# Cross scores copied out of PSUM by ScalarE, their maximum subtracted by GpSimd in SBUF, exponentials one tile later

## The edit

ScalarE copies each bank of scores from PSUM to the SBUF tile, and a bank is free once it is copied. VectorE takes the maximum of all 16 heads in one instruction from SBUF, and GpSimd subtracts it there in place. The exponential waits for GpSimd. In the list of steps `ce` of tile n-1 moves behind `cs` of tile n, and so does `cn` of tile n-1, which stood ahead of it.

```diff
         for n in range(NT + 3):
-            if 1 <= n <= NT:
-                add("cn", l, n - 1)
             tick()
             if n < NT:
                 add("cs", l, n)
+            if 1 <= n <= NT:
+                add("ce", l, n - 1)
+                add("cn", l, n - 1)
             if n >= 3:
...
             if 2 <= n < NT + 2:
                 add("ct", l, n - 2)
-            if n < NT:
-                add("ce", l, n)
             tick()
...
-                    ps, before = banks.take("cs", l, n, half, free=("dve_cs", l, n, half))
+                    ps, before = banks.take("cs", l, n, half, free=("act_cs", l, n, half))
...
+            def cs(l, n):
+                P = P_of(JX(l, n))
+                on.wait_ge(*at(*turned(JX(l, n) - 3)))
+                on.wait_ge(*at("dve_eg", 11))
+                for half in range(2):
+                    on.wait_ge(*at("pe_cs", l, n, half))
+                    act.copy(P[:, 512 * half:512 * half + 512], banks.at("cs", l, n, half)[:, :]).then_inc(up("act_cs", l, n, half), 1)
+
             def ce(l, n):
                 P = P_of(JX(l, n))
-                on.wait_ge(*at("dve_cs", l, n, 1))
+                on.wait_ge(*at("pool_cs", l, n))
...
             def cs(l, n):
-                P, x = P_of(JX(l, n)), n % 3
-                for half in range(2):
-                    hs = slice(8 * half, 8 * half + 8)
-                    v = banks.at("cs", l, n, half)[:, :].rearrange("p (h k) -> p h k", h=8)
-                    on.wait_ge(*at("pe_cs", l, n, half))
-                    dve.tensor_reduce(cmx[:, x, hs], v, AX.X, ALU.max).then_inc(up("dve_cr", l, n, half), 1)
-                    on.wait_ge(*at("dve_cr", l, n, half))
-                    on.wait_ge(*at(*turned(JX(l, n) - 3)))
-                    s = dve.tensor_tensor(P[:, 512 * half:512 * half + 512].rearrange("p (h k) -> p h k", h=8), v,
-                                          cmx[:, x, hs].unsqueeze(2).to_broadcast([128, 8, NCTX]), ALU.subtract)
-                    s.then_inc(up("dve_cs", l, n, half), 1)
+                P3, x = P_of(JX(l, n)).rearrange("p (h k) -> p h k", h=NH), n % 3
+                on.wait_ge(*at("act_cs", l, n, 1))
+                dve.tensor_reduce(cmx[:, x, :], P3, AX.X, ALU.max).then_inc(up("dve_cr", l, n), 1)
...
+            def cs(l, n):
+                P3, x = P_of(JX(l, n)).rearrange("p (h k) -> p h k", h=NH), n % 3
+                on.wait_ge(*at("dve_cr", l, n))
+                pool.tensor_tensor(P3, P3, cmx[:, x, :].unsqueeze(2).to_broadcast([128, NH, NCTX]), ALU.subtract).then_inc(up("pool_cs", l, n), 1)
```

More of the change, by code:

```diff
@@ L1109, in scalar @@
             do = dict(begin=begin, kv=kv, tn_x=tn_x, u=u, eg_a=eg_a, eg_b=eg_b, og_s=og_s, og_g=og_g, og_p=og_p, c0=c0, h0=h0, sw=sw,
-                      wv=wv, vt=vt, ce=ce, ct=ct, ln_b=ln_b, h_b=h_b, lb_g=lb_g, ln_d=ln_d, q1_a=q1_a, q1_b=q1_b, q1_d=q1_d,
+                      wv=wv, vt=vt, cs=cs, ce=ce, ct=ct, ln_b=ln_b, h_b=h_b, lb_g=lb_g, ln_d=ln_d, q1_a=q1_a, q1_b=q1_b, q1_d=q1_d,
                       q1_f=q1_f, w=w, v=v, sc=sc, tu=tu, va=va, gh=gh, cm=cm, ff1=ff1, lb_a=lb_a, lb_b=lb_b, lb_c=lb_c)
@@ L1579, in nm @@
                     pool.tensor_tensor(P4[:, a, :, :], P4[:, a, :, :], r, ALU.mult).then_inc(up("pool_nm", l, u, a), 1)
-            do = dict(begin=begin, tn_x=tn_x, u=u, eg_a=eg_a, og_p=og_p, wm=wm, wv=wv, sm_a=sm_a, cn=cn, ln_c=ln_c, ln_d=ln_d, h_c=h_c,
+            do = dict(begin=begin, tn_x=tn_x, u=u, eg_a=eg_a, og_p=og_p, wm=wm, wv=wv, sm_a=sm_a, cs=cs, cn=cn, ln_c=ln_c, ln_d=ln_d, h_c=h_c,
                       h_d=h_d, q1_h=q1_h, nm=nm)
```

## The program it belongs to

```python
def _mha(s, t, kv_w, q_w, o_w, o_b, mask):      # cross: s = context, t = normed tokens
    ...
    scores = jnp.einsum('bhqd,bhkd->bhqk', q, k) * D ** (-0.5)
    scores = jnp.where(mask[:, None] == 0, jnp.float32(-1000000000.0), scores)
    attn = jax.nn.softmax(scores, axis=-1)
    o = jnp.einsum('bhqk,bhkd->bhqd', attn, v)
    ...
def step(t, p):
    tn = _ln(t, norm_g, norm_b)
    t = _mha(tn, tn, skv, sq, sow, sob, tgt_mask) + t
    tn = _ln(t, norm_g, norm_b)
    t = _mha(src, tn, ckv, cq, cow, cob, src_mask) + t
    tn = _ln(t, pg, pb)
    t = t + (jax.nn.relu(tn @ w1 + b1) @ w2 + b2)
```

## The kernel as it stood

| | before |
|---|---|
| time, median of 3 | 3181.61 us (3177.66 to 3183.95) |
| the profiled execution's own time | 3183.78 us |
| its span in the trace | 3182.0 us |
| TensorE busy (matmul) | 2973.1 us, 93% |
| VectorE busy | 2301.0 us, 72% |
| ScalarE busy | 1922.8 us, 60% |
| GpSimd busy | 1208.0 us, 38% |
| mean granted TensorE clock | 0.978 |
| chain that ended last | PE 64%, DVE 25%, ACT 8%, issue 2% |

### One profiled run, no edit

One profiled execution on the slowest core, in us unless ns is written; L12 is line 12 of the kernel. 1 busy time (PEld: TensorE's weight loads), 2 busy tenths in 40 slices (PEclk: granted clock), 3 DMA queues, 4 the chain that ended last, 5 costly groups with the idle time before them and its releaser, 6 DMA issues.

```text
span 3182.0 us, 51616 instructions
## 1 busy us (share of the span) xinstructions
PE 2973.1 (93%) x18426; PEld 2241.7 (70%) x18426; DVE 2301.0 (72%) x6995; ACT 1922.8 (60%) x5395; POOL 1208.0 (38%) x1053
## 2 busy tenths in 40 slices
PE   6778999999999998999999999999999999999997
PEld 2666777676777776777676777777777676777675
DVE  3987776786766786766786766686766686776687
ACT  3336777546777546777545777645776645776643
POOL 1434444243444233444233444333444333444321
PEclk7889999999999999999999999999999999999999
DMA  2000000000000000000000000000000000000000
GB/s 67 27 1 28 1 1 1 28 1 29 1 1 1 22 8 29 1 1 1 22 8 29 1 1 1 22 8 28 2 1 1 22 8 18 12 1 1 1 14 14
DMA packets 17839, 36.82 MB, mean 12 GB/s; under 512 B 1904, under 2 KB 8816, under 8 KB 17456
## 3 DMA queue, kind: packets, MB, share of 16 engines
q1 hardware_dynamic: 17584, 33.53, 3.2%
HBM read 32.47 MB, written 1.05 MB: 11 GB/s over the span
## 4 chain that ended last, share of the span: by engine, by line
PE 64%; DVE 25%; ACT 8%; issue 2%; POOL 0%; DMA 0%; SPq 0%; DVEq 0%; POOLq 0%
PE ps L797 11%; PE ps L779 10%; PE ps L537 8%; PE ps L539 8%; PE ps L538 8%; PE ps L808 5%; ACT work L1066 3%; PE ps L680 3%; DVE work L1249 3%; DVE cmx L1246 3%; PE ps L850 3%; PE ps L841 2%; DVE csum L1256 2%; DVE lnbuf L1319 2%; DVE big_lo L1430 2%
## 5 line engine op out<-in xcount | busy, mean ns | idle before, releaser
L1579 POOL TENSOR_TENSOR work<-work,rden 128x512 f32<-128x512 f32 x768 | 782.5, 1040 | 892.7 <-DVE rden L1406 892.5
L1066 ACT ACTIVATE work<-work,nmx 128x256 f32<-128x256 f32 x1536 | 762.4, 497 | 376.2 <-DVE nmx L1400 376.2
L1400 DVE CUSTOM_DVE_ANT_0 work<-ps,maskb,rowscale 128x256 f32<-128x256 f32 x1536 | 651.2, 481 | 1.8 <-PE ps L539 0.3
L537 PE MATMUL ps<-big_hi,tn_hi 128*128 128x512 f32 x992 | 459.5, 463 | 27.1 <-DVE big_lo L1381 14.4
L797 PE MATMUL ps<-pt,vals 128*64 128x256 f32 x3072 | 430.4, 392 | 26.6 <-ACT pt L1072 20.5
L1410 DVE COPY pt<-ps 128x512 f32<-128x512 f32 x384 | 264.2, 688 | 240.4 <-PE ps L779 240.4
L779 PEld LDWEIGHTS ps<-ident,work 128*128 128x128 f32 x3072 | 330.7, 141 | 138.8 <-issue 115.0
L1381 DVE TENSOR_TENSOR big_lo<-ps,big_hi 128x512 fp32r<-128x512 f32 x384 | 248.2, 686 | 247.4 <-ACT big_hi L1052 247.4
L779 PE MATMUL ps<-ident,work 128*128 128x128 f32 x3072 | 418.9, 279 | 0.0
L539 PE MATMUL ps<-big_hi,tn_lo 128*128 128x512 f32 x992 | 395.9, 399 | 0.0
L538 PE MATMUL ps<-big_lo,tn_hi 128*128 128x512 f32 x992 | 391.7, 395 | 0.0
(11 more groups left out here) (218 smaller groups left out, 5165.4 us busy)
## 6 DMA issues: line engine op xcount, KB each, us to landing
stage<-in_wv SPq DMA_DIRECT2D x6, 512.0 KB, 6.9
wo<-in_wo SPq DMA_DIRECT2D x6, 512.0 KB, 3.8
stage<-in_cqT SPq DMA_DIRECT2D x6, 512.0 KB, 4.6
stage<-in_co SPq DMA_DIRECT2D x6, 512.0 KB, 6.5
stage<-in_w SPq DMA_DIRECT2D x12, 256.0 KB, 2.8
stage<-in_wqT SPq DMA_DIRECT2D x5, 512.0 KB, 5.1
stage<-in_wkT SPq DMA_DIRECT2D x5, 512.0 KB, 5.9
stage<-in_mask SPq DMA_DIRECT2D x8, 256.0 KB, 2.7
```

What stands on the lines that cost most here:

```text
L537: pe.matmul(o, l[0], r[0], start=True, stop=False)
L1066: e = act.activation(P4[:, a, h, :], P4[:, a, h, :], ACT.Exp, bias=nmx[:, x, c:c + 1], scale=-1.0, accum_out=den[:, x, c:c + 1])
L1400: k = dve.tensor_tensor_reduce(P4[:, a, h, :], ps[:, 256 * h:256 * h + 256], maskb[:, n, :], rowscale[:, n:n + 1], BIG, ALU.add, ALU.min, ...
L1579: pool.tensor_tensor(P4[:, a, :, :], P4[:, a, :, :], r, ALU.mult).then_inc(up("pool_nm", l, u, a), 1)
```

## Timing with the edit

New time over old: 1.0121, so slower.

The changed kernel takes 3220.46 us (median of 4 runs, 3218.12 to 3222.01) where the kernel before takes 3181.55 us: 38.9 us more, a ratio of 1.0121 with a 95% interval of 1.0108 to 1.0133. The forecast was 3162 us and faster. The span of the profiled execution grew from 3182.0 to 3220.2 us. TensorE's granted clock, as a mean over the span, went from 0.978 to 0.976; as an estimate from these two and the spans, that is about 7 us at most.

What follows compares the result with a forecast made beforehand. The prediction took VectorE and TensorE to bind the cross stages together. It summed 12 + 18 - 11 = 19 us saved, about 3162 us, 8 times in 10 between 3120 and 3205 us.

Steps and rivals of the forecast that it cites:

- get back 30 us: Cross stages: TensorE's idle time won back, 12 us in the first stage and about 3 us in each other, 18 us.
- a longer way of each tile: Scores to exponential grows from 2.71 to 4.29 us, 1.6 us more, counted once at each of seven stages' ends: 11 us.
- give up 1.49 us a tile: Cross stages: VectorE's 2.71 us of maxima and subtractions become one 1.218 us maximum, saving 24 us per 16-tile stage.
- fit into their idle time: Per 90 us cross stage, ScalarE takes 19 us on top of 41, GpSimd 30 us on top of 35 to 39.
- its prices: Per tile: two ScalarE copies of 0.585 us, one VectorE maximum of 1.218 us, a second GpSimd pass of about 1.90 us.
- The named way to the other side: Within stages, TensorE's transposition delayed 1.6 us in a quarter of 112 tiles: 45 us, 3226 us; slower overall given 0.26.

## Review

### Why the prediction was wrong

The prediction expected TensorE to get back 30 us, as VectorE is relieved and ScalarE and GpSimd have room for the moved passes, and took off 11 us for a longer way of each tile: 3162 us. The kernel took 3220.46 us, 38.9 us more than before.

**The main cause: small layer-norm instructions of VectorE that stand still while GpSimd works.** In the changed kernel the layer norm's five instructions on 128x4 numbers run beside GpSimd's subtraction and product, which lie back to back. The product w*y, one of them, took up to 1.83 us instead of 0.16: in 50 of 80 cases it began while a GpSimd instruction ran, and all 50 ended within about 30 ns of that one's end. The five together went from 110.0 to 159.9 us. With these instructions, and the layer norm's application behind them, exchanged in both kernels for maxima that don't stand still, the changed kernel took 3155.39 us and the kernel before 3154.00 us: a gap of 1.4 us instead of 38.9. The exchange leaves out a few steps of the layer norm, the same in both. The 1.4 us is what is left of all the rest of the change together, gains and losses.

The Trainium skill, page "SBUF — State Buffer", section "Who interferes with whom", has this rule: VectorE's second pair of SBUF ports is the only pair of GpSimd; a VectorE instruction with two SBUF inputs contends with a GpSimd instruction that reads SBUF and not with one that only writes, one in a two-port mode (which `tensor_scalar` can take, if its operands meet conditions) contends with GpSimd too, and the second to start waits for the whole of the first. The traces agree: with GpSimd's two passes exchanged for fills that only write, w*y fell from 78.9 to 29.6 us, and the 20 that were still long all ended with a two-input GpSimd instruction, none with a fill; the application, a `tensor_scalar`, then grew from a mean of 343 to 453 ns, and each of its 75 long ones ended within 0.16 us after a fill. Of `tensor_reduce` the same section says that it never contends, and the maxima stayed at 157 ns.

**Where the prediction failed: durations of before were taken as durations of after.** It let VectorE give up 1.49 us a tile, 167 us over 112 tiles, and left everything else on VectorE as it was. VectorE's busy time fell by 129 us, as the five small instructions, which its sum puts at nothing, grew by 49.9. It asked of ScalarE and GpSimd only whether the passes fit into their idle time, and not what runs beside them. The warning stood in the trace before: 80 equal instructions on 128x4 numbers (variance plus epsilon) with a mean of 380 ns and a shortest of 170 ns.

**The new order has no term of its own, and it cost the most.** The 11 us stood for the longer way through three engines alone. With the new order alone, and no work moved, the kernel took 3223.39 us, 42.7 more than the kernel before; with the sum's step alone moved behind the next tile's scores, 3213.68 us. Both lengthened the five instructions to 145 us, by 35, with GpSimd's work unchanged. That is less than the 42.7 us lost, and the exchange of the layer norm's instructions wasn't run on these two; so whether the standing still is all that the order costs by itself stays open.

**The split among the engines was right in its prices, and its gain was spent again.** The passes cost what the sum had: 1.90 us on GpSimd, 1.22 us for the maximum, 0.59 us for a copy. In the new order, with ScalarE's copies and the one maximum but no subtraction anywhere, the kernel took 3198.62 us, 24.8 less than with the order alone, and the five instructions took 145 us in both: relieving VectorE gives about what the 30 us stood for. The subtraction on GpSimd, for which the sum has no price beyond the longer way, takes 21.8 us back, and the five grow by 14.9 us with it. With the split alone in the old order the kernel took 3331.06 us: ScalarE waited 305 us for GpSimd's subtractions, where it had waited 193 us for VectorE's before, and VectorE's sums waited 225 us for exponentials, where it had been 53.

**The named way to the other side had nearly the right size, and its mechanism doesn't carry the loss.** It was the longer way of a tile that delays TensorE's transpositions, to 3226 us. These waits appeared, 49 us of them, but 42 us of them stay with the layer norm's instructions exchanged, and then the time is that of its control to 1.4 us. So that the sizes agree is luck. What the waits cost by themselves isn't shown, since the same 1.4 us also holds the gain from VectorE's relief.

### What to carry to other kernels

Before work moves to GpSimd, or changes its place in the order, list the VectorE instructions that will run beside GpSimd's and take two operands from SBUF, or go from SBUF to SBUF as a scalar operation: each can wait for a whole GpSimd instruction, however small it is itself. Look for them in a group whose mean is far above its shortest, and see what ends together with a long one. And a wait that appears on the critical engine after a change isn't its price: take the suspect away in both kernels and compare the gap. A change of several parts is also worth running part by part: here the order lost 42.7 us, the relief of VectorE won 24.8 and GpSimd's pass lost 21.8, and the whole shows only their sum.

### What the runs showed of the hardware

The standing still counts as busy time of the waiting VectorE instruction and not as idle, so the lists of waits don't hold it. Not every VectorE instruction is hit: of those that began while a GpSimd operation on two tensors ran, 105 reciprocals of 128x16 in the changed kernel kept their 253 ns, and 15 maxima of 128x1024 from SBUF, with over 0.3 us of GpSimd's operation still to come, their 1.22 us.

What GpSimd does decides too. With its subtraction and product exchanged for fills, all 38 long products of two 128x4 tensors (v*y and w*y) ended with a GpSimd instruction on two tensors that was still there, and none with a fill. The scale and shift behind them, which takes one tensor and constants, was long 18 times, and all 18 ended with a fill.

The kernel before pays for this as well: with the instructions exchanged it took 3154.00 us instead of 3180.33 us, though this leaves out a part of the layer norm.
